# Backtracking 16 alignments block by block along the skew of the waves, instead of column by column across all blocks

### What is the reference?

```python
def row_step(prev_row, d_row):                  # R[i, j], the cost of the best path to (i, j)
    first = d_row[0] + prev_row[0]
    def col_step(left, inp):
        d_ij, up, diag = inp
        r = d_ij + jnp.minimum(jnp.minimum(up, left), diag)
        return (r, r)
...
def step(carry, _):                             # the path, from its end to (0, 0)
    i, j, done = carry
    choice = jnp.argmin(jnp.stack([cd, cu, cl]))    # diagonal, up or left
    ni = jnp.where(choice <= 1, i - 1, i)
    nj = jnp.where((choice == 0) | (choice == 2), j - 1, j)
...
contrib = small[i_idx] * valid[:, None].astype(small.dtype)
expanded = jnp.zeros((T_large, d), dtype=small.dtype).at[j_idx].add(contrib)
```

### Which lines change?

The choices are written by ScalarE into bf16 rows `Vw` that stay in the order of the waves; the copies to `Vcol` are gone. The backtrack goes over the waves in reverse: at one step each block is at its own column, with a limit of its own (row number within the block, 1 to 188, 0 for a block that the path is not in). If a block finds no choice, the path has left it: GpSimd computes that flag times the limit, and a matmul with a shifted matrix (256 in it) gives the block above a limit beyond all its rows. It arrives two steps later, as the blocks are two waves apart. The context loads and the key and value projections are issued earlier and in pieces between the steps. At the end eight matmuls gather the rows of a batch.

```diff
-DIAG = 2.0 ** -12
+DIAG = 2.0 ** -8
+NV = SLOTS - 1
...
+    put("above", 256 * ((p[None, :] == p[:, None] - 1) & (p[:, None] % NBLK > 0)))
...
-            sp.wait_ge(v_put, 16 * puts)
             sp.dma_start(ckT, keys_T[:, :, (NC - 1) * KC:NK]).then_inc(a_in, 16)
+            sp.dma_start(gather.rearrange("p k m -> p (k m)"), cst_h[:, cw:cw + NBLK * 128]).then_inc(in_gather, 16)
+            sp.dma_start(nat[0][0:KC], ctx.rearrange("b (p c) d -> p b c d", c=NC)[:, 0:8]).then_inc(in_nat, 16)
+            sp.wait_ge(v_u, NV // 2)
             sp.dma_start(nat[1][0:KC], ctx.rearrange("b (p c) d -> p b c d", c=NC)[:, 8:16]).then_inc(in_nat2, 16)
...
+            for i in range(NV - 3):
+                pool.wait_ge(b_max, i + 1)
+                pool.tensor_scalar(gone[:, i:i + 1], found[:, NV - 1 - i:NV - i], 0.5, limit[:, i:i + 1],
+                                   ALU.is_lt, ALU.mult).then_inc(b_out, 1)
...
+            def entered(i):
+
+                pe.wait_ge(b_out, i + 1)
+                pe.matmul(PS[:, 4 + i % 2, 0:1], above[:], gone[:, i:i + 1], start=True, stop=True).then_inc(b_next, 1)
...
+            for i in range(NV - 3):
+                entered(i)
+                if KEYS_AT <= i < KEYS_AT + NB:
+                    key_piece(i - KEYS_AT)
+                if VALUES_AT <= i < VALUES_AT + NB:
+                    value_piece(i - VALUES_AT)
+            pe.wait_ge(in_gather, 16)
+            pe.wait_ge(b_place, 1)
+            for k in range(NBLK):
+                last = pe.matmul(PS[:, 6, 0:NQ - 1], gather[:, k, :], place[:, 1 + LAG * k:LAG * k + NQ],
+                                 start=(k == 0), stop=(k == NBLK - 1))
+            last.then_inc(e_all, 1)
...
-                act.activation(Rv[:, 2 * m:2 * m + 2, 1:SW], PS[:, 6, 0:2 * BR].rearrange("p (n r) -> p n r", n=2),
-                               ACT.Relu).then_inc(v_u, 1)
+                act.activation(Vw[:, 2 * m:2 * m + 2, :], PS[:, 6, 0:2 * BR].rearrange("p (n r) -> p n r", n=2),
+                               ACT.Relu, bias=C("vbias"), scale=0.5).then_inc(v_u, 1)
...
-            dve.wait_ge(v_put, 16 * puts)
...
-            for n in range(NQ - 1):
-                if n:
-                    dve.wait_ge(b_e, n)
-                dve.scalar_tensor_tensor(mrow[:], C("rows"), E[:, NQ - n:NQ - n + 1], C("rows"), ALU.is_le, ALU.mult).then_inc(b_g, 1)
-                dve.wait_ge(b_g, n + 1)
-                dve.tensor_tensor_reduce(mrow[:], mrow[:], Vcol[:, NQ - 1 - n, :],
-                                         1.0, 0.0, ALU.mult, ALU.max, vmax[:]).then_inc(b_max, 1)
-                dve.wait_ge(b_max, n + 1)
-
-                dve.transpose(e8[:], vmax[:].to_broadcast([128, 32])).then_inc(b_t, 1)
-                dve.wait_ge(b_t, n + 1)
-                dve.tensor_tensor_reduce(e8[:], e8[:], C("same"), 1.0, 0.0, ALU.mult, ALU.max,
-                                         E[:, NQ - 1 - n:NQ - n]).then_inc(b_e, 1)
+            dve.tensor_copy(limit[:, 0:1], C("start")).then_inc(b_in, 1)
+            dve.wait_ge(v_u, NV // 2)
+            for i in range(NV - 1):
+                v = NV - 1 - i
+                dve.wait_ge(b_in, i + 1)
+                dve.scalar_tensor_tensor(mrow[:], rowb[:], limit[:, i:i + 1], rowb[:], ALU.is_le, ALU.mult).then_inc(b_g, 1)
+                dve.wait_ge(b_g, i + 1)
+                dve.tensor_tensor_reduce(mrow[:], mrow[:], Vw[:, v, :],
+                                         1.0, 0.0, ALU.mult, ALU.max, found[:, v:v + 1]).then_inc(b_max, 1)
+                dve.wait_ge(b_max, i + 1)
+                if i == NV - 2:
+                    break
+                if i:
+                    dve.wait_ge(b_next, i)
+                    dve.tensor_tensor(limit[:, i + 1:i + 2], found[:, v:v + 1], PS[:, 4 + (i - 1) % 2, 0:1], ALU.max).then_inc(b_in, 1)
+                else:
+                    dve.tensor_copy(limit[:, 1:2], found[:, v:v + 1]).then_inc(b_in, 1)
+            link(dve.tensor_scalar(place[:, 1:NV], found[:, 1:NV], 0.0, C("base"), ALU.is_gt, ALU.mult))
+            dve.tensor_tensor(place[:, 1:NV], place[:, 1:NV], found[:, 1:NV], ALU.add).then_inc(b_place, 1)
+            dve.wait_ge(e_all, 1)
```

More of the change, by code:

```diff
@@ L26 @@
 SW = BR + 1
-VG = 7
 NG = (SLOTS - 1) // 2
@@ L32 @@
 STEPS_AFTER = {11: (1, 2), 12: (2, 3), 13: (3, 4), 14: (4, 5), 15: (5, SLOTS)}
-DIAG = 2.0 ** -12
+DIAG = 2.0 ** -8
+KEYS_AT, VALUES_AT = 2, 26
+NV = SLOTS - 1
 STEEP = 2.0 ** 13
@@ L43, in const_layout @@
 def const_layout():
-    names = [("ident", 128), ("shift", 128), ("same", 32), ("ones", 128), ("rows", BR), ("edge", 1),
-             ("first", SW), ("sel", 4), ("key", NC), ("rank8", 8), ("rank4", 8), ("late", 16), ("own", NB), ("half", 2), ("zero", 128), ("tiny", 1), ("keyh", NC), ("end", NC)]
+    names = [("ident", 128), ("shift", 128), ("ones", 128), ("rows", BR), ("edge", 1),
+             ("first", SW), ("sel", 4), ("key", NC), ("rank8", 8), ("rank4", 8), ("late", 16), ("own", NB), ("half", 2), ("zero", 128), ("tiny", 1), ("keyh", NC), ("end", NC), ("start", 1), ("base", 1), ("vbias", 1), ("above", 128)]
     at, out = 0, {}
@@ L63, in const_values @@
     put("shift", (p[None, :] == p[:, None] + 1) & (p[None, :] % NBLK > 0))
-    put("same", np.arange(32)[None, :] // NBLK == (p[:, None] % 32) // NBLK)
     put("ones", 1.0)
-    put("rows", BR * (p[:, None] % NBLK) + np.arange(BR)[None, :])
+    put("rows", 1 + np.arange(BR)[None, :])
     put("edge", np.where(p[:, None] % NBLK == 0, BIG, 0.0))
@@ L74, in const_values @@
     put("key", NC * p[:, None] + np.arange(NC)[None, :])
-    put("keyh", NC * p[:, None] + np.arange(NC)[None, :] + 0.5)
+    put("keyh", NC * p[:, None] + np.arange(NC)[None, :] + 0.2)
     put("end", 1.0 - STEEP * (NC * p[:, None] + np.arange(NC)[None, :]))
     put("tiny", TINY)
+    put("start", np.where(p[:, None] % NBLK == NBLK - 1, NK - BR * (NBLK - 1), 0))
+    put("base", BR * (p[:, None] % NBLK) - 1)
+    put("vbias", 0.5 - DIAG / 2)
+    put("above", 256 * ((p[None, :] == p[:, None] - 1) & (p[:, None] % NBLK > 0)))
     put("rank8", NE - np.arange(8))
@@ L81, in const_values, with gather_values @@
     put("late", np.r_[NC - np.arange(NC), NC, np.zeros(3)])
-    return c
+    return np.concatenate([c, gather_values()], axis=1)
+def gather_values():
+    p = np.arange(128)
+    same = p[:, None] // NBLK == p[None, :] // NBLK
+    k = np.arange(NBLK)[None, :, None]
+    return (same[:, None, :] & (p[:, None, None] % NBLK == k)).astype(np.float32).reshape(128, NBLK * 128)
 SMALL = [("wq", 128), ("wk", 128), ("wv", 128), ("wred", 16), ("gate", 8), ("bq", 1), ("bk", 1),
@@ L126, in flamingo @@
         weigh = sb("weigh", [128, 3, 128], BF16)
-        mrow = sb("mrow", [128, BR])
+        mrow = sb("mrow", [128, BR], BF16)
+        rowb = sb("rowb", [128, BR], BF16)
+        above = sb("above", [128, 128], BF16)
+        found = sb("found", [128, NV])
+        limit = sb("limit", [128, NV])
+        gone = sb("gone", [128, NV], BF16)
+        place = sb("place", [128, NV])
         sm = sb("sm", [128, 640])
@@ L148, in flamingo @@
         Rv = R[:].rearrange("p (t c) -> p t c", c=SW)
-        Vcol = VM[:, 0:NQ * BR].rearrange("p (j r) -> p j r", r=BR)
+        Vw = VM[:, 0:NV * BR // 2].bitcast(BF16).rearrange("p (v r) -> p v r", r=BR)
+        gather = VM[:, 9216:9216 + NBLK * 128].rearrange("p (k m) -> p k m", k=NBLK)
         Mk = VM[:].rearrange("p (c b q) -> p c b q", c=NC, b=NB)
@@ L181, in flamingo @@
         tg = small_area(0, 4)
-        E = small_area(8, NQ + 1)
-        vmax = sb("vmax", [128, 1])
-        e8 = sb("e8", [128, 32])
         wgn = small_area(96, 16)
@@ L202, in flamingo @@
         Eb = sb("Eb", [128, NB * (NQ + 1)])
-        Ed = HS[:, NT * 128:NT * 128 + NB * (NQ + 1)]
+        Ed = HS[:, NT * 128:NT * 128 + NB * (NQ - 1)]
         G1v = HS[:, 0:2 * NB * NQ].rearrange("p (n b q) -> p n b q", n=2, b=NB)
@@ L242, in flamingo @@
         v_u = sem("choice_made")
-        v_put = sem("choice_placed")
+        in_gather = sem("in_gather")
         b_g = sem("back_mask")
         b_max = sem("back_blockmax")
-        b_t = sem("back_transposed")
-        b_e = sem("back_max")
+        b_in = sem("back_limit")
+        b_out = sem("back_block_left")
+        b_next = sem("back_block_entered")
+        b_place = sem("back_rows_of_batch")
+        e_all = sem("back_rows_gathered")
+        k_bank = sem("attn_k_bank")
         e_tab = sem("e_diag")
@@ L336, in flamingo @@
         NLN = 4
[L338 to L346, removed]
         @block.sync
         def _(sp):
-            sp.dma_start(cst[:], cst_h).then_inc(in_cst, 16)
+            sp.dma_start(cst[:], cst_h[:, 0:cw]).then_inc(in_cst, 16)
             xs = x.rearrange("(t h) q d -> h q t d", h=2)
@@ L563, in _, with key_piece, value_piece @@
             pe.wait_ge(w_edge, SLOTS - 2)
-            project(0)
+            def entered(i):
+                pe.wait_ge(b_out, i + 1)
```

(88 more changed lines are left out.)

### What did one profiled run look like?

One profiled execution on the slowest core, in us unless ns is written; L12 is line 12 of the kernel. 1 busy time (PEld: TensorE's weight loads), 2 busy tenths in 40 slices (PEclk: granted clock), 3 DMA queues, 4 the chain that ended last, 5 costly groups with the idle time before them and its releaser, 6 DMA issues.

```text
span 530.8 us, 7115 instructions
## 1 busy us (share of the span) xinstructions
PE 374.5 (71%) x2427; PEld 241.2 (45%) x2427; DVE 338.4 (64%) x979; ACT 211.7 (40%) x374; POOL 78.7 (15%) x88
## 2 busy tenths in 40 slices
PE   1698585689884240001996999976788658999996
PEld 0243232344441130000793677763576545677664
DVE  3543268799993688887753333858889164855443
ACT  3187265687785030000732343331378523222221
POOL 9100013244441000000000000000576200000000
PEclk9999696555555585555697599995699966999999
DMA  9989887745554433300007400000000000000001
GB/s 271 381 276 275 199 189 176 161 128 160 159 171 148 141 130 133 131 23 0 2 2 221 206 1 1 1 1 0 1 2 2 4 2 1 1 1 0 2 1 35
DMA packets 36059, 49.62 MB, mean 93 GB/s; under 512 B 4274, under 2 KB 33443, under 8 KB 35635
## 3 DMA queue, kind: packets, MB, share of 16 engines
q1 hardware_dynamic: 36019, 49.12, 31.0%
HBM read 37.94 MB, written 5.88 MB: 83 GB/s over the span
## 4 chain that ended last, share of the span: by engine, by line
PE 44%; DVE 32%; DMA 9%; ACT 7%; issue 6%; SPq 1%; POOL 0%; DVEq 0%; ACTq 0%; POOLq 0%
PE PS L612 10%; DVE R L1050 5%; PE PS L622 5%; PE PS L584 4%; DVE mrow L1070 4%; PE PS L781 4%; PE PS L783 4%; DVE mrow L1072 4%; PE PS L501 3%; DVE PS L1038 3%; PE PS L508 3%; PE PS L737 3%; DMA dist<-CA 3%; ACT CA L940 2%; DVE e L1076 2%
## 5 line engine op out<-in xcount | busy, mean ns | idle before, releaser
L1138 DVE SCALAR_TENSOR_TENSOR X<-PS,sm,X 128x128 f32<-128x128 f32 x128 | 36.0, 344 | 36.0 <-PE PS L612 35.8
L517 PEld LDWEIGHTS PS<-R,cst 128*128 128x128 f32 x138 | 33.0, 297 | 49.5 <-DVE R L1050 39.0
L442 POOL TENSOR_TENSOR diff<-R 128x188 f32<-128x188 f32 x70 | 34.8, 498 | 114.0 <-DVE PS L1043 112.7
L517 PE MATMUL PS<-R,cst 128*128 128x1 f32 x138 | 38.5, 348 | 15.8 <-DVE R L1050 8.9
L1050 DVE TENSOR_TENSOR_SCAN R<-PS,R 128x188 f32<-128x188 f32 x70 | 42.2, 603 | 5.5 <-ACT R L824 5.5
L570 PE MATMUL PS<-HS,cst 128*128 128x456 f32 x4 | 3.4, 1008 | 57.8 <-DVE HS L1082 57.8
L501 PE MATMUL PS<-CA,cst 128*64 128x376 f32 x128 | 29.1, 535 | 20.6 <-ACT CA L811 12.6
L453 POOL TENSOR_TENSOR CA<-CA,mrun 112x2000 f32<-112x2000 f32 x8 | 28.2, 3529 | 103.3 <-DVE mrun L1224 103.3
L1029 DVE TENSOR_SCALAR CA<-PS,st 128x376 f32<-128x376 f32 x32 | 19.4, 609 | 36.1 <-PE PS L508 24.9
L975 ACT ACTIVATE CA<-PS 128x448 f32<-128x448 f32 x32 | 17.4, 543 | 56.8 <-PE PS L783 53.6
L894 ACT ACTIVATE HS<-Eb,cst 128x896 f32<-128x896 f32 x12 | 12.4, 1042 | 62.8 <-DVE Eb L1087 61.7
(11 more groups left out here) (178 smaller groups left out, 773.2 us busy)
## 6 DMA issues: line engine op xcount, KB each, us to landing
VM<-in_ctxT SPq DMA_DIRECT2D x8, 752.0 KB, 10.3
CA<-in_ctx SPq DMA_DIRECT2D x8, 750.0 KB
R<-in_ctx SPq DMA_DIRECT2D x1, 6000.0 KB
dist<-CA SPq DMA_DIRECT2D x32, 165.4 KB
R<-dist SPq DMA_DIRECT2D x7, 661.5 KB, 9.2
VM<-R SPq DMA_DIRECT2D x56, 82.2 KB, 3.8
CA<-in_ctxT SPq DMA_DIRECT2D x4, 752.0 KB, 11.3
VM<-in_ctxT SPq DMA_DIRECT2D x4, 744.0 KB, 7.8
```

Of the source, the lines that this page charges most:

```text
L442: pool.tensor_tensor(slot(diff[:, (t - 1) // 2 % 3], t - 1), Rv[:, t - 1, 1:SW], Rv[:, t - 1, 0:BR], ALU.subtract).then_inc(v_g, 1)
L517: pe.matmul(PS[:, 7, t:t + 1], C("shift"), Rv[:, t, BR:BR + 1], start=True, stop=True).then_inc(w_shift, 1)
L1138: ins = dve.scalar_tensor_tensor(X[:, 4 * th + t, :], PS[:, 6 + th, 128 * t:128 * t + 128], cf[:, 4 * th + t, e:e + 1], X[:, 4 * th + t, : ...
```

### How long did it take before?

| what | value |
|---|---|
| median of three runs | 535.89 us |
| the profiled execution's own time | 532.62 us |
| its span in the profile | 530.8 us |
| PE, DVE, ACT, POOL busy | 374.5, 338.4, 211.7, 78.7 us |
| DVE busy from 176.3 to 249.3 us (the backtrack) | 65.37 of 73.0 us |
| PE busy in the same stretch | 9.95 us, granted clock 0.57 |

### Did it help?

The edit saved 1.4% of the run time.

The changed kernel takes 528.12 us (median of four runs, 526.95 to 528.76) against 535.39 us (four runs, 533.61 to 537.46) of the kernel before: ratio 0.986, 95% interval 0.9819 to 0.9902. The gain is 7.3 us where 15 were forecast; the time lies inside the range of 509 to 531 us, near its upper end. It is clear of the noise, but at 1.4 per cent it is small: if a kernel counts as faster only from 2 per cent on, this one counts as the same, to which the prediction had given 0.04.

What follows compares the result with a forecast made beforehand. The prediction took VectorE alone to bound the kernel where the change acts. It summed -9.1 us (wait), -9 (loop) and +3 (work behind the loop) to about -15 us, so 520 us, range 509 to 531 us.

Steps and rivals of the forecast that it cites:

- the wait that was taken away: Between last choice and backtrack: without copies the backtrack can begin at once, about 9.1 us gone, all on the path.
- I take 64 us: Backtrack loop of 69 steps: 0.92 us a step if one long operation gains from bf16; 9 us gained from 72.97.
- The single-element maximum: In each loop step, replacing transpose and second reduction: estimated at no more than the 192 ns of the 32-element reduction.
- three gaps of 20 ns: Between VectorE's operations in a loop step: three gaps of some 20 ns, within 1.02 us a step without bf16 gain.
- The signal through GpSimd and PE: In the backtrack loop: GpSimd and PE have a whole step of slack for their signal and were expected to fit.
- the strongest way to the other side: Loop: signal exceeds its slack, a step takes 1.33 us, 69 take 92 us, kernel near 548 us; chance of slower 0.07.
- The work behind the loop: After the loop, on the path: two short VectorE operations, eight gather matmuls and a second copy add an estimated 3 us.

### Why was the prediction half right: the wait was worth it, bf16 was not?

**The main cause of the gain is the wait that was taken away, not a faster loop.** Before, VectorE stood 9.12 us between the last choice and the backtrack, because copies of choices lay between; after, 0.03 us. This term was predicted at 9.1 us and came out so on the two chains of waits; no run put the whole of it back.

Why it was so long the prediction had put down to the copies. They were less than half of it. With four copies put back into the changed kernel the wait was 3.9 us, and the kernel took 531.36 us. With the copies left in the kernel before, but its loads of context rows moved behind them, the wait was 4.2 us and the last copy landed in 2.15 us instead of 7.11. So about 4 us are the issues and the landing of the copies, and about 5 us that context rows stood ahead of them in the same queue. The change removes both: it drops the copies, and loads half of the context in one piece while the waves run. Moved behind the copies instead, those rows held up the other half of the context, the path sums waited for it for 22.25 us, and the kernel took 550.77 us.

**The step that failed: "I take 64 us" for the loop.** Each of its 69 steps has two long operations on 188 elements, the mask and the reduction. The prediction had worked out 70 us if bf16 brought nothing, 64 if one of the two ran at two elements at a time, 57 if both did, and took the middle, with no row in which such an operation gained from bf16. Neither did gain. The mask took 413 ns in bf16 and 415 in f32 before, the reduction 354 and 353; with the row numbers and masks of the changed kernel put back to f32 they took 414 and 354, and the kernel 527.54 us. The loop took 71.2 us, 1.035 a step, and gained 1.7 us where 9 were forecast. That is 7.3 of the 8.9 us by which the path (-6.2 us, sum below) fell short of the forecast (-15.1). The size of what was hoped for was right: with both operations over only half the elements a step took 0.84 us and the kernel 512.08 us.

What the runs point to is the kind of operation. With the mask made by an operation of one tensor source on the same bf16 tiles, it took 271 ns and the kernel 517.31 us; that kernel leaves out the product with the row number. The Trainium skill, "Vector Engine (DVE) Microarchitecture Reference", section "5.1 Performance modes — why throughput varies by op and dtype", lists copy, cast, tensor_scalar and tensor_tensor as the operations for which the 16-bit mode of two elements per cycle is enabled; the mask, a scalar_tensor_tensor, is not in that list. The trace agrees for the mask, with 413 ns in bf16 against 414 in f32; the one-source form at 271 ns fits, though no run here has it in f32. Nor need the 271 ns come from bf16: in the trace of the kernel before, with 512 elements in f32, the one-source form took 483 ns and a scalar_tensor_tensor 752.

**The single-element maximum**, which takes the place of the transpose and the second reduction, was bounded by 192 ns and took 155. With 69 steps this is 2.6 us in the prediction's favour. The time between the operations took all of it back: the prediction allowed three gaps of 20 ns, 0.06 us a step, and the trace has 0.11 us beside the three operations, some 3.6 us more over the loop. That is why the loop took 71.2 us and not the 70 of the case without bf16.

**The signal through GpSimd and PE did not bind.** That it would take longer than its slack, and the kernel 548 us, was the strongest way to the other side. It tells a block that the path has entered it. GpSimd takes 304 ns for one element a partition and the matmul 186 ns, and the result is there 0.43 us before its use. With VectorE's wait for it taken away the step stayed at 1.04 us and the kernel at 527.49 us. The 32 pieces of the projections between the signals cost nothing on the path either: a step takes 1.03 to 1.04 us with them and without.

**The work behind the loop** was estimated at 3 us and added 4.2: two short operations of 0.27 and 0.24 us and the gather of 3.64 us, with a little back from a narrower broadcast (3.30 us against 3.41). Four matmuls of 456 columns had been the yardstick; eight of 55 columns in f32 took more than those four, probably because each brings weights of its own: the weight loads are busy for 3.5 us in all beside 3.6 us of matmuls. No run took the two apart.

In sum, -9.1 for the wait, -1.7 for the loop, +4.2 behind it and +0.4 in the choices and path sums make -6.2 us on the path; the medians differ by 7.3, with an interval of about 2 us to either side.

### What carries over to other kernels?

Before a narrower type is counted as time, look whether the trace has the same operation, not just the same engine, running faster in that type; if it has none, take the time of the wide type as the likeliest case and the faster one as the chance. When a short transfer lands late, look at what was issued ahead of it in its queue: here 5 of 9 us of waiting for copies were a bulk load that was not needed until the path sums. Moving it has a price of its own, if something else then queues behind it. A loop that trades a cross-partition reduction for a signal through two other engines is safe as long as the signal has a whole step to arrive in, and the timeline shows how much of it is left.

### What did the runs show of the hardware that was not expected?

A GpSimd operation on one element a partition took 304 ns, six tenths of what another one takes for 188 elements (498 ns, the differences beside the waves). A VectorE maximum of one element took 155 ns with one operand in PSUM and 159 with both in SBUF.

PE was busy for 32.6 of 71.2 us of the loop after the change, against 9.95 of 73.0 before, yet its granted clock was 0.50 in the loop after and 0.57 in the loop before: half of full speed, the 1.2 GHz level, for all of the one and most of the other. The path sums behind it ran at 0.90 in both. After the change:

```profile
169.90:241.10 71.20, 32.61 (x131) 20.52 (x131) 64.02 (x275) 7.43 (x18) 20.39 (x67) 0.50 0.21 87
241.10:253.60 12.50, 10.63 (x26) 5.88 (x27) 4.04 (x7) 2.13 (x3) 0.00 (x0) 0.50 0.01 1
253.60:277.50 23.90, 23.90 (x388) 23.52 (x388) 16.23 (x32) 12.15 (x14) 0.04 (x1) 0.90 0.01 2
```

The columns are the stretch, its length, the busy us of PE, weight loads, VectorE, ScalarE and GpSimd, the granted clock, the DMA share and GB/s. The gather in the middle row runs at the low level too: the clock rose only with the path sums.
